# Bias rows spread over the partitions at the start, and the norms' inverse root on ScalarE

## The chip, the cores and the metric

The kernel runs on eight cores of one Trainium2 chip. Each core does one of the eight batch elements, with no traffic between cores. The time of an execution is that of its slowest core, in microseconds (us) on the device. Five queues run on a core side by side and are ordered by semaphores alone: TensorE (PE; its weight loads are PEld), VectorE (DVE), ScalarE (ACT), GpSimd (POOL) and SyncE (SP), which issues nearly all DMAs.

## The reference

Two blocks of a conditioned transformer, cut to what matters. A core has x of 112 tokens and a context of 375 tokens, 256 wide, with 16 heads of 16.

```python
# block 0: cross attention, both sides normed and modulated
xq, xkv = ada_ln(x, c, Wss_q), ada_ln(ctx, c, Wss_kv)      # (x - mu) / sqrt(var + 1e-5), scaled, shifted
q, k, v = xq @ Wq + bq, xkv @ Wk + bk, xkv @ Wv + bv
x = x + softmax(q k^T / 4) v @ Wp + bp
# block 1
m = silu(c) @ ada_w + ada_b                                # shifts, scales and two gates
h = layer_norm(x) * (1 + scale_msa) + shift_msa            # eps 1e-6
x = x + (mha(h @ qkv_w + qkv_b) @ self_o_w + self_o_b) * gate_msa
q, kv = layer_norm(x, g, b) @ q_w + q_b, ctx @ kv_w + kv_b
x = x + mha(q, k, v) @ cross_o_w + cross_o_b
h = layer_norm(x) * (1 + scale_mlp) + shift_mlp
x = x + (gelu(h @ mlp_w1 + mlp_b1) @ mlp_w2 + mlp_b2) * gate_mlp
```

All biases are drawn at random, so none can be left out.

## The kernel before

The order of each queue is written out by hand, one Python function per engine. All work of a core is one chain of small steps: 112 tokens stand on the partitions, and a matrix product has 112 to 375 columns. Float products of TensorE show as two rows each in the trace (a row count of x2 is one product).

**Head.** SyncE issues the inputs: `cols` (the conditioning and the column biases), the context in two pieces, `x`, `mod_w0`, `wkv0`, `mod_w1`, `rows` (nine rows of 256: the biases that run along the columns) and then the other weights. TensorE runs 18 filling products (`keep_warm`, L304), spreads silu(c) over the partitions (L309), runs 40 more fillers and transposes the normed context. VectorE forms the statistics of context and x, adds eps, and waits for GpSimd, which raises to the power -0.5 (`reciprocal_root`, L1134); then it writes `ctx_shift` and two thirds of the normed context, sums the modulation products (L892), modulates (L1075), and goes on to the norm of x. Keys and queries are split into three bf16 parts (high, middle, low). The parts of the keys go by DMA into `k_stack`, where each head has 96 rows; the query stack is made by TensorE with selecting products (`stack`, L368). The first scores (L382) need both.

**Cross attention** (a = 0 and a = 2; 0 is block 0, 2 the second one of block 1). Heads come in four groups. `scores` (L382) gives the maxima to VectorE (L979); GpSimd splits minus the maximum in two bf16 parts (L1155, L1157); TensorE (L392) and ScalarE (L763) append them to the query stack; `scores_t` (L403) gives transposed scores that ScalarE exponentiates (L771); `values` (L415) multiplies them with v, `output` (L429) projects, VectorE divides (L1023 to L1030) and adds to x (`residual`, L1035).

**Self attention** (a = 1). The same without stacks (L455 to L489); VectorE takes the maxima (L991) and divides (L1000 to L1007) in two halves. On GpSimd the gate is multiplied into the output weights (`fold_rows_of`, L1149) and the output's bias row (`fold_row`, L1145), and then it splits the keys of the second cross attention (L1170 to L1178), which SyncE stacks.

**Biases of rows.** A bias that runs along the columns is added by a product of a row of ones with the bias row, one row deep, which opens the accumulation: `values_bias` (L339, seven of them), `output_bias` (L424, three), the gates' (L314) and the last one's (L675). Values go from PSUM to `v` by ScalarE (`values_out`, L758).

**Norms.** `x_statistics` (bn_stats, bn_aggr, add eps) on VectorE, `x_root` on GpSimd, `x_normalized` on VectorE (L936), two transposes on TensorE (L330), modulation of one half by ScalarE (L729) and one by VectorE (L945). There are four norms of x and one of the context. Ahead of the last one ScalarE runs one tiny gelu (L871), for which its function table is loaded.

## Time and profile before

| | |
|---|---|
| median of 3 runs | 113.14 us (110.35 to 118.28) |
| profiled execution | 107.37 us |
| its span on the slowest core | 105.5 us (cores from 103.1) |
| PE busy | 90.3 us, 86% |
| DVE busy | 53.7 us, 51% |
| ACT busy | 45.3 us, 43% |
| POOL busy | 27.8 us, 26% |
| moved by DMA | 12.21 MB, nearly all before 42 us |

The span runs from the first to the last instruction of a core. "Busy" is the union of an engine's instructions; a matmul's end is modelled, so successive ones overlap in the rows. The chain of waits is followed back from the last instruction; its rows have a start, a duration on the chain and what it was. The granted clock of TensorE is 1.0 on all cores.

### The profile page before, as it was taken

Reading aid. Unit: us, or ns where it says so; the run is one execution under the profiler, and the core shown is the slowest. Engines: PE = TensorE matmul, PEld = TensorE weight load, DVE = VectorE, ACT = ScalarE, POOL = GpSimd, SP = SyncE. Lnnn points to the kernel's source line nnn. Section 1 sums busy time; section 2 is a strip of 40 time slices with the busy share of each in tenths; the row PEclk is TensorE's granted clock in tenths of the full one; section 3 lists DMA queues with packets and bytes.
Section 4 is the critical chain, followed back from the end, with each engine's and each line's share of the span. In section 5 each row is a group of like instructions: output and inputs, shape, how many; then the busy total and the mean of one; then the engine's idle time right before and its main releaser. Section 6 shows DMA issues by size and latency. Waiting matters only on the chain.

```text
span 105.5 us, 2917 instructions; the slowest of 8 cores (103.1 to 105.5 us)
## 1 busy us (share of the span) xinstructions
PE 90.3 (86%) x948; PEld 64.7 (61%) x948; DVE 53.7 (51%) x163; ACT 45.3 (43%) x98; POOL 27.8 (26%) x66
## 2 busy tenths in 40 slices
PE   0779689928979989997998999998899999799990
PEld 0679546717645646646867466696565656489960
DVE  1587798408577735342551444353977845531001
ACT  5752253412557863353234111324567887004420
POOL 6904000000204100028478500409854100020000
DMA  1779997799999894040001550000000000000001
GB/s 15 172 184 306 326 324 229 181 226 350 339 354 301 309 342 149 0 104 9 6 3 34 145 148 1 6 0 0 0 6 0 3 6 0 0 9 0 0 0 43
DMA packets 6398, 12.21 MB, mean 116 GB/s; under 512 B 850, under 2 KB 4210, under 8 KB 6127
## 3 DMA queue, kind: packets, MB, share of 16 engines
q1 hardware_dynamic: 5808, 11.65, 36.3%
q10 hardware_dynamic: 576, 0.38, 1.5%
q8 instruction: 8, 0.13, 0.5%
q14 instruction: 6, 0.05, 0.1%
HBM read 9.56 MB, written 0.11 MB: 92 GB/s over the span
## 4 chain that ended last, share of the span: by engine, by line
PE 60%; DMA 14%; DVE 9%; issue 6%; ACT 3%; SPq 2%; ACTq 1%; POOLq 1%; DVEq 1%; POOL 1%
DMA mod_w<-in_mod_w 9%; PE banks L415 7%; PE banks L403 6%; PE banks L382 5%; DMA k_stack<-k_parts 5%; PE banks L344 4%; PE banks L687 4%; PE banks L304 3%; PE banks L693 3%; PE banks L339 3%; PE banks L429 3%; DVE minus_max L979 3%; PE banks L357 2%; PE banks L482 2%; PE banks L489 2%
## 5 line engine op out<-in xcount | busy, mean ns | idle before, releaser
L979 DVE TENSOR_REDUCE minus_max<-banks 112x2 f32<-112x750 f32 x16 | 14.4, 935 | 10.4 <-PE banks L382 10.3
L771 ACT ACTIVATE prob<-banks 125x448 f32<-125x448 f32 x24 | 12.7, 544 | 6.1 <-PE banks L403 4.9
L304 PE MATMUL banks<-ident_bf 128*128 128x128 bf16 x172 | 13.0, 239 | 2.4 <-POOL ident L1186 2.4
L304 PEld LDWEIGHTS banks<-ident_bf 128*128 128x128 bf16 x172 | 11.9, 109 | 3.0 <-issue 2.7
L382 PE MATMUL banks<-k_stack,q_stack 96*112 96x375 bf16 x32 | 7.5, 331 | 3.5 <-DMA k_stack<-k_parts 1.9
L415 PE MATMUL banks<-prob,values 125*32 125x112 f32 x192 | 9.2, 269 | 0.3 <-issue 0.3
L1155 POOL CAST minus_max_parts<-minus_max 112x4 bf16<-112x4 f32 x8 | 2.4, 304 | 26.4 <-DVE minus_max L979 26.4
L1134 POOL TENSOR_TENSOR x_rstd<-x_veps,minus_half 112x1 f32<-112x1 f32 x4 | 2.2, 562 | 26.8 <-DVE x_veps L930 26.8
L403 PE MATMUL banks<-q_stack,k_stack 98*128 98x112 bf16 x96 | 8.4, 213 | 0.8 <-ACT q_stack L763 0.5
L750 ACT ACTIVATE q_stack<-banks 96x448 bf16<-96x448 f32 x8 | 4.3, 540 | 9.9 <-PE banks L368 7.7
L403 PEld LDWEIGHTS banks<-q_stack,k_stack 98*128 98x128 bf16 x96 | 5.5, 97 | 4.6 <-issue 4.2
L1149 POOL TENSOR_TENSOR w<-w,gate 128x256 f32<-128x256 f32 x8 | 5.6, 726 | 3.3 <-DVE parts_q L973 3.3
L382 PEld LDWEIGHTS banks<-k_stack,q_stack 96*112 96x112 bf16 x32 | 3.2, 129 | 5.2 <-issue 4.8
L892 DVE SCALAR_TENSOR_TENSOR mod_products<-mod_w,cond_silu_row 128x256 f32<-128x256 f32 x16 | 6.0, 416 | 0.5 <-DMA mod_w<-in_mod_w 0.4
L368 PEld LDWEIGHTS banks<-parts_q,select_q 128*96 128x96 bf16 x96 | 5.4, 123 | 1.3 <-issue 1.1
L368 PE MATMUL banks<-parts_q,select_q 128*96 128x112 bf16 x96 | 5.9, 213 | 0.1
L415 PEld LDWEIGHTS banks<-prob,values 125*32 125x32 f32 x192 | 4.1, 108 | 3.0 <-issue 1.4
L758 ACT ACTIVATE values<-banks 125x256 f32<-125x256 f32 (+1 forms) x7 | 2.7, 383 | 7.0 <-PE banks L344 7.0
L429 PE MATMUL banks<-wo,attn_t 128*112 128x256 f32 x16 | 4.9, 400 | 0.6 <-DVE attn_t L1030 0.6
L763 ACT ACTIVATE q_stack<-banks 2x448 bf16<-2x448 f32 x8 | 4.3, 537 | 1.6 <-PE banks L392 1.4
L339 PE MATMUL banks<-rows,ones 1*125 1x256 f32 (+1 forms) x14 | 4.8, 422 | 0.1
L687 PEld LDWEIGHTS banks<-x_t,w 128*128 128x128 f32 x32 | 4.4, 191 | 0.5 <-issue 0.2
(130 smaller groups left out, 159.4 us busy)
## 6 DMA issues: line engine op xcount, KB each, us to landing
mod_w<-in_mod_w SPq DMA_DIRECT2D x4, 512.0 KB, 10.3
w<-in_w SPq DMA_DIRECT2D x2, 1024.0 KB, 15.3
k_stack<-k_parts SPq DMA_DIRECT2D x20, 93.8 KB, 2.3
wo<-in_wo SPq DMA_DIRECT2D x3, 512.0 KB, 10.4
wkv<-in_wkv SPq DMA_DIRECT2D x2, 512.0 KB, 6.9
wqkv<-in_wq SPq DMA_DIRECT2D x1, 768.0 KB, 7.7
wq<-in_wq SPq DMA_DIRECT2D x2, 256.0 KB, 9.2
ada_gates<-in_ada_gates SPq DMA_DIRECT2D x1, 512.0 KB, 5.4
```

The source lines that it names most:

```text
L304: pe.matmul(ps[:, bank, 0:P], sh.ident_bf[:, :], sh.ident_bf[:, :], start=True, stop=True)
L339: pe.matmul(ps[0:KEYS[a], V_BANKS[a][t], 0:C], sh.ones[0:1, 0:KEYS[a]], row(sh, f"bv{a}"), start=True, stop=False)
L368: last = pe.matmul(ps[0:DEEP, STACK_BANK[what, g], j * T:(j + 1) * T], sh.sel[:, head % HC, w, :], sh.parts[what][:, m, w, :], start=w == ...
L382: last = pe.matmul(ps[0:T, SCORE + 2 * u + j, 0:L], sh.q_st[0:DEEP, h, :], sh.k_st[a][0:DEEP, h, 0:L], start=True, stop=True)
L403: last = pe.matmul(ps[:, SCORE_T + n % 2, j * T:(j + 1) * T], sh.k_st[a][:, h, t * KT:t * KT + P], sh.q_st[:, h, :], start=True, stop=True)
L415: last = pe.matmul(ps[j * E:(j + 1) * E, PV, 0:T], sh.v[a][:, t, g * GH + j, :], sh.prob[n % NPROB][0:KT, j * T:(j + 1) * T], start=t == 0 ...
L429: last = pe.matmul(ps[0:T, OUT_BANK[a], 0:C], sh.ot[:, g, 0:T], sh.wo[a][:, g, :], start=False, stop=g == NG - 1)
L687: last = pe.matmul(ps[:, HID_BANKS[m % len(HID_BANKS)], 0:T], sh.w1[:, c, m * P:(m + 1) * P], sh.xt[1][:, c, :], start=c == 0, stop=c == C ...
L771: act.activation(sh.prob[n % NPROB][0:KT, :], ps[0:KT, SCORE_T + n % 2, 0:GH * T], ACT.Exp, scale=SCALE).then_inc(sg.exp_done, 1)
L892: dve.scalar_tensor_tensor(sh.product[:, o, :], sh.mod_w[i][:, o, :], 1.0, sh.silu_row[:, :], ALU.mult, ALU.mult, accum_out=sh.mod_raw[:, ...
L979: dve.tensor_reduce(sh.nmax[:, h:h + 2], ps[0:T, SCORE + 2 * u:SCORE + 2 * u + 2, 0:L], AX_X, ALU.max, negate=True).then_inc(sg.max_done, 1)
L1149: pool.tensor_tensor(weights[:, k, :], weights[:, k, :], sh.gate[i][:, :], ALU.mult).then_inc(sg.gate_folded, 1)
```

## The change

1. The bias rows are spread over the partitions once, early. The DMA of `rows` is issued ahead of that of `x`. Three products of a row of ones with two bias rows each (1 x 512) stand behind the spread of silu(c), and 20 of the 40 fillers are left. ScalarE copies each result to `spread_rows`. The keys wait for the third copy, since the banks are used again.
2. `values_bias` and `output_bias` are gone; the first product of each accumulation starts it. GpSimd adds the values' bias to `v` for the cross attentions (`values_biased`) and the output's bias to x between a norm and its residual (`x_biased`); in the self attention VectorE adds it as it takes the values out of PSUM (`self_values_out`), in place of ScalarE, ahead of its last maximum. The self attention's output bias is multiplied by the gate in its spread form.
3. The root is exp(-0.5 ln(var + eps)) on ScalarE, two instructions at a place in its queue; the eps addition on VectorE and the power on GpSimd are gone. The tiny first exponential becomes a logarithm. The last tiny gelu moves behind the last norm's root and ScalarE's half of the modulation.
4. Order: the second cross attention's values products are all done before its norm; the second gate moves from ahead of that norm's transposes to behind the queries' projection, where 6 fillers are left of 24, and two banks of the query stack are swapped; GpSimd's foldings of `w2` lie between the parts of the maxima, and start after the additions.

The diff, cut to its core:

```diff
+    def spread_rows():
+        for i, bank in enumerate(SPREAD_BANKS):
+            pe.matmul(ps[:, bank, 0:2 * C], sh.ones[0:1, :], sh.rows[0:1, i * 2 * C:(i + 1) * 2 * C], start=True, stop=True).then_inc(sg.spread_psum, 1)
...
     silu_on_all_partitions()
-    keep_warm(START_BANK, 40)
+    pe.wait_ge(sg.rows_in, 16)
+    pe.wait_ge(sg.ones_set, 1)
+    spread_rows()
+    keep_warm(START_BANK, 20)
     context_transposes()
...
+    pe.wait_ge(sg.spread_done, 3)
     keys(0, 0, 0)
...
     project("q2", 1)
-    keep_warm(IDLE_SCORE_BANK, 24)
+    gate(1)
+    keep_warm(IDLE_SCORE_BANK, 6)
+    pe.wait_ge(sg.v_copied, 2 * NT)
+    stack("q2", 0)
     pe.wait_ge(sg.gate_read, 2)
-    stack("q2", 0)
...
+    def context_root():
+        act.wait_ge(sg.eps_set, 2)
+        act.wait_ge(sg.ctx_aggr, NT)
+        act.activation(sh.ctx_ln[:, :], sh.ctx_mv[:, :, 1], ACT.Ln, bias=sh.eps[0:KT, 0:1]).then_inc(sg.ctx_ln, 1)
+        act.wait_ge(sg.ctx_ln, 1)
+        act.activation(sh.ctx_rstd[:, :], sh.ctx_ln[:, :], ACT.Exp, scale=-0.5).then_inc(sg.ctx_rstd, 1)
+
+    def x_root(n):
+        act.wait_ge(sg.x_aggr, n + 1)
+        if n > 0:
+            act.wait_ge(sg.xn_done, n)
+        act.activation(sh.ln[:, :], sh.mv[:, 1:2], ACT.Ln, bias=sh.eps[0:T, 1:2] if n else sh.eps[0:T, 0:1]).then_inc(sg.x_ln, 1)
+        act.wait_ge(sg.x_ln, n + 1)
+        act.activation(sh.rstd[:, :], sh.ln[:, :], ACT.Exp, scale=-0.5).then_inc(sg.x_rstd, 1)
...
+    for i, bank in enumerate(SPREAD_BANKS):
+        act.wait_ge(sg.spread_psum, i + 1)
+        act.activation(sh.spread[:, i * 2 * C:(i + 1) * 2 * C], ps[:, bank, 0:2 * C], ACT.Copy).then_inc(sg.spread_done, 1)
+    context_root()
     act.wait_ge(sg.ctx_shift, 1)
...
+    x_root(3)
+    x_modulated(3)
     act.activation(sh.warm_gelu[:, :], sh.ones[:, 0:1], ACT.Gelu_apprx_tanh).then_inc(sg.gelu_loaded, 1)
-    x_modulated(3)
...
+    def self_values_out():
+        dve.wait_ge(sg.v_psum, NT + 1)
+        dve.wait_ge(sg.spread_done, 3)
+        dve.tensor_tensor(sh.v[1][:, 0, :, 0:D], ps[0:T, SELF_V_BANK, 0:C].rearrange("p (h d) -> p h d", d=D),
+                          spread(sh, "bv1", T).rearrange("p (h d) -> p h d", d=D), ALU.add).then_inc(sg.v1_done, 1)
...
+    def values_biased(a, t):
+        pool.wait_ge(sg.v_copied, a // 2 * NT + t + 1)
+        v = sh.v[a][:, t, :, 0:D]
+        pool.tensor_tensor(v, v, spread(sh, f"bv{a}", KT).rearrange("p (h d) -> p h d", d=D), ALU.add).then_inc(sg.v2_done if a else sg.v0_done, 1)
+
+    def x_biased(a):
+        pool.wait_ge(sg.xn_done, a + 1)
+        if a == 1:
+            pool.wait_ge(sg.row_folded, 1)
+        pool.tensor_tensor(sh.x[:, :], sh.x[:, :], spread(sh, f"bo{a}", T), ALU.add).then_inc(sg.x_biased, 1)
```

Three places of the queues. Here a float product is one row, and only lines of the program tell before and after apart. First ScalarE's queue in the head, from the copy of silu(c) to its part of the normed context. Before:

```order
L825 ACTIVATE cond_silu_row<-banks 128x256
L827 ACTIVATE ctx_norm<-ctx_tokens,ctx_shift,ctx_rstd 125x256
L831 ACTIVATE ctx_norm_t<-banks,mod 128x375
L734 ACTIVATE k_parts<-banks,cols 128x375
L729 ACTIVATE x_t<-banks,mod 128x112
```

and in the changed kernel:

```order
L846 ACTIVATE cond_silu_row<-banks 128x256
L849 ACTIVATE spread_rows<-banks 128x512 x3
L730 ACTIVATE ctx_ln<-ctx_mv,eps 125x3
L732 ACTIVATE ctx_rstd<-ctx_ln 125x3
L852 ACTIVATE ctx_norm<-ctx_tokens,ctx_shift,ctx_rstd 125x256
L738 ACTIVATE x_ln<-x_mv,eps 112x1
L740 ACTIVATE x_rstd<-x_ln 112x1
L857 ACTIVATE ctx_norm_t<-banks,mod 128x375
```

The context's root stands behind three copies that wait for TensorE; on TensorE the three broadcasts stand where 20 fillers were.

Second, TensorE's queue from the second self attention product with v to the query stack of the second cross attention. Before:

```order
L339 MATMUL banks<-rows,ones 125x256
L489 MATMUL banks<-wo,attn_t_pair 112x256 x2
L344 MATMUL banks<-wkv,ctx_t 125x256 x2
L314 MATMUL banks<-rows,ones 128x256
L316 MATMUL banks<-ada_gates,cond_silu 128x256 x2
L339 MATMUL banks<-rows,ones 125x256
L330 MATMUL banks<-ident,x_norm 128x112 x2
L304 MATMUL banks<-ident_bf 128x128 x12
L357 MATMUL banks<-x_t,wq 128x112 x4
L304 MATMUL banks<-ident_bf 128x128 x24
L368 MATMUL banks<-parts_q,select_q 96x112 x24
```

and in the changed kernel:

```order
L501 MATMUL banks<-wo,attn_t_pair 112x256 x2
L359 MATMUL banks<-wkv,ctx_t 125x256 x4
L317 MATMUL banks<-ident_bf 128x128 x4
L348 MATMUL banks<-ident,x_norm 128x112 x2
L317 MATMUL banks<-ident_bf 128x128 x12
L372 MATMUL banks<-x_t,wq 128x112 x4
L327 MATMUL banks<-rows,ones 128x256
L329 MATMUL banks<-ada_gates,cond_silu 128x256 x2
L317 MATMUL banks<-ident_bf 128x128 x6
L383 MATMUL banks<-parts_q,select_q 96x112 x24
```

The bias products are gone, two values products have come forward, and the gate (a bias row and two products) stands between the projection and the stack.

Third, GpSimd's queue in the second cross attention. Before:

```order
L1149 TENSOR_TENSOR w<-w,gate 128x256 x5
L1155 CAST minus_max_parts<-minus_max 112x4
L1157 TENSOR_TENSOR minus_max_parts<-minus_max,minus_max_parts 112x4
L1149 TENSOR_TENSOR w<-w,gate 128x256 x3
L1155 CAST minus_max_parts<-minus_max 112x4
```

and in the changed kernel:

```order
L1190 TENSOR_TENSOR x_tokens<-x_tokens,spread_rows 112x256
L1184 TENSOR_TENSOR values<-values,spread_rows 125x16x16 x3
L1200 CAST minus_max_parts<-minus_max 112x4
L1202 TENSOR_TENSOR minus_max_parts<-minus_max,minus_max_parts 112x4
L1194 TENSOR_TENSOR w<-w,gate 128x256 x2
L1200 CAST minus_max_parts<-minus_max 112x4
L1202 TENSOR_TENSOR minus_max_parts<-minus_max,minus_max_parts 112x4
L1194 TENSOR_TENSOR w<-w,gate 128x256 x2
```

Four additions come first, and the eight foldings lie two, two, three and one behind the four groups' parts.

## Rows read from the trace of the kernel before

**Rows 1.** The page: chain by engine; two groups (busy us, mean ns | idle)
```profile
PE 60%; DMA 14%; DVE 9%; issue 6%; ACT 3%; SPq 2%; ACTq 1%; POOLq 1%; DVEq 1%; POOL 1%
...
L771 ACT ACTIVATE prob<-banks 125x448 f32<-125x448 f32 x24 | 12.7, 544 | 6.1 <-PE banks L403 4.9
...
L1149 POOL TENSOR_TENSOR w<-w,gate 128x256 f32<-128x256 f32 x8 | 5.6, 726 | 3.3 <-DVE parts_q L973 3.3
```

**Rows 2.** Spans and granted clocks of the two slowest cores
```profile
core 4: 105.5 us, clock 1.000
core 5: 104.0 us, clock 1.000
```

**Rows 3.** Timeline of core 1, head (start us, us, engine, line, operation)
```profile
5.92 1.19 PE L309 MATMUL banks<-ident,cond_silu 128*128 128x128 f32 x4 [1.42 <-DVE cond_silu L888]
6.91 4.47 PE L304 MATMUL banks<-ident_bf 128*128 128x128 bf16 x40
...
9.02 0.16 DVE L916 SCALAR_TENSOR_TENSOR ctx_shift<-ctx_mv,ctx_rstd 125x3 f32<-125x3 f32 x1 [0.22 <-POOL ctx_rstd L1134]
...
22.07 0.65 PE L382 MATMUL banks<-k_stack,q_stack 96*112 96x375 bf16 x3
```

**Rows 4.** Timeline of core 5, from the context's norm to the first scores
```profile
10.52 0.16 DVE L916 SCALAR_TENSOR_TENSOR ctx_shift<-ctx_mv,ctx_rstd 125x3 f32<-125x3 f32 x1 [0.23 <-POOL ctx_rstd L1134]
...
14.06 1.50 PE L334 MATMUL banks<-ctx_norm_t,wkv 128*128 128x375 f32 x4 [1.29 <-DVE ctx_norm_t L1075]
...
16.13 0.44 ACT L729 ACTIVATE x_t<-banks,mod 128x112 f32<-128x112 f32 x1
...
22.65 0.81 PE L382 MATMUL banks<-k_stack,q_stack 96*112 96x375 bf16 x4
```

**Rows 5.** Chain of core 4 in order of time (start us, us, what)
```profile
17.71 5.73 DMA k_stack<-k_parts
...
23.57 0.51 PE banks L382 x2
...
39.36 0.61 PE banks L424 x2
...
69.29 1.34 PE banks L304 x24
...
97.05 0.43 PE banks L693 x2
```

**Rows 6.** Timeline of core 4, the second norm's root
```profile
45.49 0.18 DVE L928 BATCH_NORM_AGGREGATE x_mv<-x_stats 112x2 f32<-112x6 f32 x1
...
46.14 0.54 POOL L1134 TENSOR_TENSOR x_rstd<-x_veps,minus_half 112x1 f32<-112x1 f32 x1 [10.86 <-DVE x_veps L930]
...
46.86 0.41 DVE L936 TENSOR_SCALAR x_norm<-x_tokens,x_mv,x_rstd 112x256 f32<-112x256 f32 x1 [0.93 <-POOL x_rstd L1134]
```

**Rows 7.** Timeline of core 4, TensorE: first fillers, bias products, gate
```profile
6.90 3.39 PE L304 MATMUL banks<-ident_bf 128*128 128x128 bf16 x40
...
52.71 0.65 PE L339 MATMUL banks<-rows,ones 1*112 1x256 f32 x2
...
62.18 0.69 PE L339 MATMUL banks<-rows,ones 1*125 1x256 f32 x2
...
65.34 1.13 PE L316 MATMUL banks<-ada_gates,cond_silu 128*128 128x256 f32 x4
```

**Rows 8.** Timeline of core 4, ScalarE around the last norm
```profile
88.27 1.28 ACT L871 ACT_TABLE_LOAD   x1
...
94.80 0.44 ACT L729 ACTIVATE x_t<-banks,mod 128x112 f32<-128x112 f32 x1 [5.03 <-PE banks L330]
96.26 1.25 ACT L875 ACTIVATE hidden<-banks,cols 128x112 f32<-128x112 f32 x3 [1.02 <-PE banks L687]
```

**Rows 9.** Timeline of core 4, VectorE's multiplication in the two divisions
```profile
58.36 0.57 DVE L1004 TENSOR_TENSOR scaled_blocks<-pv_blocks,block_rden 128x112 f32<-128x112 f32 x1
...
61.78 0.28 DVE L1004 TENSOR_TENSOR scaled_blocks<-pv_blocks,block_rden 128x112 f32<-128x112 f32 x1
```

More of the change, by code:

```diff
@@ L417, in values, with output @@
         last.then_inc(sg.pv_psum, 1)
-    def output_bias(a):
-        if a == 1:
-            pe.wait_ge(sg.self_max, GH)
-        else:
+    def output(a, g):
+        if g == 0:
             pe.wait_ge(sg.max_done, PAIRS * (a // 2 + 1))
-        pe.matmul(ps[0:T, OUT_BANK[a], 0:C], sh.ones[0:1, 0:T], row(sh, f"bo{a}"), start=True, stop=False)
-    def output(a, g):
         pe.wait_ge(sg.ot_done, a // 2 * (NG + 2) + g + 1)
-        last = pe.matmul(ps[0:T, OUT_BANK[a], 0:C], sh.ot[:, g, 0:T], sh.wo[a][:, g, :], start=False, stop=g == NG - 1)
+        last = pe.matmul(ps[0:T, OUT_BANK[a], 0:C], sh.ot[:, g, 0:T], sh.wo[a][:, g, :], start=g == 0, stop=g == NG - 1)
         if g == NG - 1:
@@ L632, in tensor_program @@
     values_of_context(2, 0, 1)
-    values_bias(2, 1)
     self_output(1, 0)
     self_output(1, 1)
-    values_of_context(2, 1, 0)
-    values_of_context(2, 1, 1)
-    gate(1)
-    values_bias(2, 2)
+    for t in (1, 2):
+        for c in range(CH):
+            values_of_context(2, t, c)
+    keep_warm(IDLE_SCORE_BANK, 4)
     x_transposes(2)
@@ L845, in scalar_program @@
     cross_attention(0)
-    for m in range(CH):
-        key_high(2, m)
-        key_full(m)
+    key_high(2, 0)
+    key_full(0)
+    key_high(2, 1)
+    x_root(1)
+    key_full(1)
     gate_out(0)
@@ L1058, in vector_program @@
     dve.memset(sh.seed[:, :], 0.0).then_inc(sg.seed_set, 1)
+    for i in range(2):
+        dve.memset(sh.eps[:, i:i + 1], EPS[i]).then_inc(sg.eps_set, 1)
     dve.memset(sh.scaled[:, :, D:E], 0.0).then_inc(sg.self_pads_set, 1)
@@ L1104, in vector_program @@
         self_odd_queries(m)
-    for i in range(GH):
+    for i in range(GH - 1):
         self_maximum(i)
+    self_values_out()
+    self_maximum(GH - 1)
     dve.wait_ge(sg.out_psum, 1)
@@ L1197, in gpsimd_program @@
     pool.wait_ge(sg.pads_set, 2)
[L1198 to L1204 removed]
+    pool.wait_ge(sg.low, SPLIT_NO["q0", 1] + 1)
+    pool.wait_ge(sg.spread_done, 3)
+    x_biased(0)
+    values_biased(0, 0)
+    values_biased(0, 1)
+    maximum_parts(0, 0)
+    maximum_parts(0, 1)
+    values_biased(0, 2)
     maximum_parts(0, 2)
     maximum_parts(0, 3)
[L1207 removed]
     pool.wait_ge(sg.xn_done, 2)
```

141 lines of the change are left out of this document (68 added, 73 removed).

## The prediction, as it was made

> **What bounds the kernel now.** I read the page first: TensorE's own work makes 60% of the chain that ended last, so this is a chain through TensorE that is handed over to the other engines and back [rows 1]. Time on TensorE between two hand-overs therefore counts, if no other engine ends later. Then the cores: core 4 ends at 105.5 us, core 5 second at 104.0, and the page is core 4's [rows 2]. Then the chain of core 4 in order of time. It says why that core is last: a transfer into the key stack, issued at 17.7, lands 5.73 us later, and the first scores start at 23.57 [rows 5]. Cores 1 and 5 start them at 22.07 and 22.65 [rows 3, 4]. From there core 5 needs 104.0 - 22.65 = 81.35 us and core 4 needs 82.0. So two parts are to be priced: the head up to the first scores, and the 81.35 us behind it.
>
> **The head gets longer.** The changed TensorE queue does the three broadcasts (1 row by 512 float columns each) where half of the 40 filling products stood, and the ScalarE queue does three copies of 128x512 ahead of the root of the context norm. So the root, the normalization, the modulation and the keys all wait for the third copy. The price hangs on TensorE's clock. On core 1 the 40 products of 128 columns from 6.91 on take 4.47 us, 0.11 each, while 24 of the same later take 1.34, 0.056 each [rows 3, 5]. The granted clock is 1.0 in both; by pace the first stretch is at the 1.2 GHz level and the later at 2.4. At the fast level a float product over 256 columns costs 0.43 (97.05) to 0.61 (39.36) [rows 5]. Three in a row over 512 columns follow the first: 0.86 each fast and 1.7 slow, in all 2.6 or 5.1. Core 1 shows no fast stretch before 11.1, so it pays about 5.1: broadcasts from 6.9 to 12.0. The copy of 448 columns takes 0.54 [rows 1], 512 are 0.6: done at 12.8. Logarithm and exponential of three columns are not in this trace; each lies between nothing and the 0.44 of x_t's 112 columns [rows 8]; I take 0.2 each, nearer to the small size, and 0.1 for each hand-over. ctx_shift then starts at 13.4, where it started at 9.02 on core 1 and 10.52 on core 5 [rows 3, 4].
>
> Behind it VectorE hardly stalls on core 5: 5.61 us from ctx_shift to x_t, 6.52 more to the first scores [rows 4]. 13.4 + 5.6 + 6.5 = 25.5. Of the two bias products removed there (0.62 each) the first hides behind the low part of the queries and the second partly behind the landing of the key stack, so I take 0.4 off: first scores at **25.1** on every core with the slow pace. That is 3.0 later than core 1, 2.5 than core 5, but only 1.5 than core 4, whose late landing has no successor: its stack transfers go out about three microseconds later, when the weights ahead of them are in. The earlier transfer of the rows is 9 KB; x and the modulation weights behind it come one issue later (0.3) and are needed later still: nothing.
>
> **Behind the first scores, in order.** (a) First layer: two bias products leave the chain. The one of the output is worth its 0.61 [rows 5]; the one of the last values chunk only 0.35, since ScalarE's copy of the maxima then ends last. **-0.95.** The additions on GpSimd cost one fold each (0.73 for 128x256 [rows 1]) in time it spends waiting. (b) Self attention: four bias products, the first at 52.71 and the last at 62.18 [rows 7]. Their rows have 0.65 and 0.69 with modelled ends; I take 0.62 each, near the 0.61 of the output's. VectorE's addition (0.4) takes the place of ScalarE's copy; the maximum it is put ahead of is needed later. Following the queue to the second half's outputs I find 2.3 of the 2.5. The root saves only 0.1: ScalarE does it behind the second key part, and the gate products end just ahead of the transposes. Against it, GpSimd's key splitting starts 1.2 later and now meets both divisions: the same VectorE multiplication takes 0.57 at 58.36 under a GpSimd cast and 0.28 at 61.78 alone [rows 9]. I take 0.3 (0 to 1.0). **-2.1.** By the Trainium skill's page "SBUF — State Buffer", section "Who interferes with whom", a VectorE instruction with two SBUF inputs contends with a GpSimd instruction that reads SBUF, and the later one waits for all of the other. That is what row 58.36 looks like; by the rule both divisions could lose up to a splitting step each.
>
> (c) Second cross attention, up to its first scores. A root now: x_mv ends at 45.67 and x_norm starts at 46.86, 1.19 with GpSimd's 0.54 between [rows 6]. By ScalarE I take 0.8: 0.4 less (between 0 and 0.7). But the gate of the last layer (1.7 with its bias row) and six fillers (0.33) stand where 24 fillers took 1.34: 0.7 more, all ahead of the query stack [rows 5, 7]. **+0.3.** (d) The rest of that layer: the last values products are gone from it (worth 0.6), the output bias 0.6; GpSimd's folds of w2 now lie between the maxima's parts, three ahead of the last ones, and meet VectorE's modulation sums: 0.25 lost (0 to 0.9). **-0.95.** (e) Last norm and MLP: root -0.35. The load of the gelu table, 1.28, was done at 88.27, seven microseconds ahead of need; now it stands behind x_t, which ended at 95.24, and the first hidden activation ran at 96.26 [rows 8]. It becomes 0.1 later than before though x_t is 0.35 earlier, and TensorE feels 0.2 of that. **-0.15.**
>
> **Sum.** -0.95 - 2.1 + 0.3 - 0.95 - 0.15 = -3.85. 25.1 + 81.35 - 3.85 = 102.6, with 0.2 for the scatter between cores 102.8. The profiled execution took 107.37 for a span of 105.5, so 1.87 lie around it: 104.7, that is **2.7 us or 2.5% less**. The runs shown have a median of 113.14 and go from 110.35 to 118.28, all above the profiled one. I carry the 2.7 over: **110.4**. Note what it is made of: against core 5, an ordinary core, the kernel gains 1.2 us only.
>
> **Rivals.** *The fast pace comes early* (0.20). Core 4's 40 fillers took 3.39 in place of 4.47, so they sped up near 9 us [rows 3, 7]; if that is so on all cores, the broadcasts end at 10.5, the first scores start at 23.7 and 1.4 more is gained: 109.0. Against it: one core that stays slow sets the time, and core 1 does to 11.1 at least. *The pace stays slow into the keys* (0.15), because the broadcasts use one row of the array, or the breaks about them are longer. The keys' products (1.50 for the first half on core 5 [rows 4]), their second half and the queries' would double. It breaks even when 2.7 us of such fast work has turned slow, about at the end of the keys; with the queries and what is next it is 3.5 more: 113.9, slower than before. For it: nothing in the trace shows one-row products alone. Against: core 5 runs its keys fast at 14.06, after breaks too. *Port collisions* (0.15): 1.0 in (b) and 0.9 in (d) instead of 0.55, and ones in (a) that I have at nothing, 1.5 to 2 in all: 112. *Hidden anyway* (0.03): ScalarE and VectorE end last behind each removed product; only the head changes: 114.3. *Table switches* (0.02): if logarithm and exponential were in two tables, each of five roots would cost two loads of 1.28 [rows 8], some 10 us in the chain: 120. The changed program as built has two loads, at the start and ahead of the gelu, as before. The Trainium skill's "ScalarE: Activation LUTs", section "Table sets: the hidden batching unit", names a set that holds both functions; by it no root loads anything.
>
> **Chances.** The forecast has 0.45. 2% is about what a measurement of this kernel can tell, here 2.3 us, so the forecast at 2.7 with an error of 1 is split 0.28 beyond it and 0.17 within. Faster: 0.28 + 0.17 of the first rival = 0.45. Slower: a third of the slow pace, 0.05, with 0.03 of collisions, 0.01 of hidden work and 0.02 of the tables = 0.11. Within: 0.44. The range goes from 106.1 (the lowest run shown, less the 4.1 of the early pace, rounded down) to 113.9 (the slow pace).
>
> **What would show it.** First scores at 25 on most cores, the third broadcast ending near 12, ctx_shift near 13.4: head right. x_norm less than 0.9 behind x_mv: roots right. A first self residual some 2.3 nearer to its norm: (b). VectorE multiplications of twice their time under GpSimd's splitting: port collisions. The gelu table load between x_t and the hidden rows: (e). It is wrong if the first scores start before 24 or after 26.5, or if the stretch behind them is not between 76.5 and 79 on an ordinary core.

## The result, and the profile after

The changed kernel takes **111.72 us** (median of 20 executions, 110.11 to 113.05), the kernel before 110.12 beside it (20 executions, 106.68 to 119.02). The ratio of comparable executions is **1.034, 95% interval 1.027 to 1.042: slower**. It was forecast 2.5% faster. The ratio leaves out executions in which one die lagged at a lower granted TensorE clock or which took over 1.5% longer than the kernel's fastest; the medians of all executions are only 1.5% apart.

The profiled execution took 111.09 us for a span of 109.3. Its page is of core 3. First the cores, which answer to [rows 2]:

```profile
core 0: 105.0 us, clock 1.000
core 1: 105.0 us, clock 1.000
core 2: 105.0 us, clock 1.000
core 3: 109.3 us, clock 0.969
core 4: 104.3 us, clock 1.000
core 5: 105.2 us, clock 1.000
core 6: 106.2 us, clock 1.000
core 7: 104.0 us, clock 1.000
```

Two things are to be told apart. Seven cores at full clock end at 104.0 to 106.2, where an ordinary core of before ended at 103.1 to 104.0: about 1.2 later, where the forecast had 102.6 to 102.8. The eighth has a granted clock of 0.969 and ends 4 us behind them.

The page's chain (by engine) and three groups, to be held against [rows 1] (busy us, mean ns | idle before, releaser):

```profile
PE 59%; DVE 15%; issue 9%; ACT 7%; DMA 6%; ACTq 1%; DVEq 1%
...
L791 ACT ACTIVATE prob<-banks 125x448 f32<-125x448 f32 x24 | 12.9, 544 | 5.1 <-PE banks L418 4.5
...
L1190 POOL TENSOR_TENSOR x_tokens<-x_tokens,spread_rows 112x256 f32<-112x256 f32 x3 | 2.2, 723 | 27.7 <-DVE parts_q L1001 27.6
...
L336 PE MATMUL banks<-rows,ones 1*128 1x512 f32 x6 | 5.5, 1083 | 0.0
```

It is still a chain through TensorE, but VectorE's share of it has risen from 9 to 15%. GpSimd's additions cost 0.72 each, as forecast, in time it spent waiting. The head of core 1, chain in order of time (start, us, what), answers to [rows 3]:

```profile
5.88 1.20 PE banks L322 x4
7.08 5.41 PE banks L336 x6
12.49 2.25 PE banks L317 x20
14.73 1.25 PE banks L342 x6
15.99 1.28 PE banks L317 x12
...
17.43 1.50 PE banks L352 x4
```

The broadcasts (L336) take 5.41 us, at the 1.2 GHz level as forecast. But behind them the 20 fillers that were kept take 2.25 more, at 0.11 each, so at the same slow level, and the context transposes (L342) 1.25. In the timeline the transposes start at 14.53 where they started at 11.17 on that core: TensorE's queue binds here, and not the norm's root, which is ready at 13.8:

```profile
L945 DVE SCALAR_TENSOR_TENSOR ctx_shift<-ctx_mv,ctx_rstd x1: 163/163/163, 13.8 to 13.8; 125x3 f32<-125x3 f32 x1
```

The first scores follow at 25.49 on core 1 and at 25.3 to 26.7 on all:

```profile
25.49 0.82 PE L397 MATMUL banks<-k_stack,q_stack 96*112 96x375 bf16 x4
```

By stretches, between the same milestones, on cores at full clock (us; a residual counts from the start of VectorE's addition):

| stretch | before, core 1 | after, core 7 | after, core 1 | forecast change |
|---|---|---|---|---|
| start to first scores | 22.07 | 25.55 | 25.49 | +3.0 |
| to the first residual (a) | 20.34 | 19.32 | 20.37 | -0.95 |
| to the second residual (b) | 19.68 | 18.10 | 18.11 | -2.1 |
| to the second layer's scores (c) | 8.24 | 8.46 | 8.47 | +0.3 |
| to the third residual (d) | 18.98 | 18.40 | 18.40 | -0.95 |
| to the end (e) | 14.17 | 14.19 | 14.19 | -0.15 |

Core 1 loses in (a) all that was gained. The waits ahead of the transposed scores (L418) of core 3 show where:

```profile
42.49 0.45 PE L418 MATMUL banks<-q_stack,k_stack 98*128 98x112 bf16 x4 [1.17 <-ACT prob L791]
```

TensorE sits idle 1.17 us there (1.01 on core 1, 0.4 to 0.8 on five others, under 0.35 on core 7; no core of before has it). And behind that, core 3's clock falls (TensorE, its weight loads, VectorE, ScalarE, GpSimd, then PEclk, DMA share, GB/s):

```profile
36.00:40.00 4.00, 3.59 (x64) 2.31 (x63) 3.03 (x11) 3.26 (x9) 0.39 (x2) 1.00 0.97 326
40.00:44.00 4.00, 2.83 (x34) 1.59 (x38) 1.68 (x8) 2.12 (x5) 0.00 (x0) 0.83 1.00 333
44.00:48.00 4.00, 4.00 (x34) 2.85 (x30) 1.03 (x4) 0.00 (x0) 0.00 (x0) 0.75 0.58 197
48.00:52.00 4.00, 3.68 (x14) 1.90 (x12) 1.45 (x4) 2.92 (x8) 0.02 (x1) 1.00 0.28 72
52.00:56.00 4.00, 3.37 (x16) 3.29 (x16) 1.16 (x4) 1.09 (x3) 3.86 (x6) 0.61 0.01 2
```

The granted clock goes to half (1.2 GHz) twice, each time right behind an idle stretch of TensorE: 1.17 us at 42.5 and 0.76 at 52.6, the wait for the norm. Such a stretch isn't always followed by a drop: core 6 stood 1.21 us ahead of its first scores and core 1 1.01 us at 41.3, and both kept a granted clock of 1.0. The DMA share also tells that the weights are still being transferred at 44; their bulk goes out behind the key stack, which is now 3 us later.

Of the cores of all executions of the changed kernel 57 in 160 show a granted clock of 0.99 or less; of the kernel before, beside the experiments, 71 in 216. So the drops were there before, in nearly the same share of cores (36% and 33%), and every one of the 20 and of the 27 executions had at least one; only the profiled execution of the kernel before had none.

### The profile page after: what moved, and what is told of

Read it like the earlier page. It is cut to its first block, busy times and chain, and to the rows that moved or that the text cites. A ratio compares the mean times of both kernels' runs of the same rounds, so it can differ in the third digit from the quotient of the medians.

```text
span 109.3 us, 2859 instructions; the slowest of 8 cores (104.0 to 109.3 us)
## 1 busy us (share of the span) xinstructions
PE 91.3 (84%) x900; PEld 64.5 (59%) x900; DVE 54.4 (50%) x161; ACT 48.7 (45%) x110; POOL 31.2 (29%) x69
## 4 chain that ended last, share of the span: by engine, by line
PE 59%; DVE 15%; issue 9%; ACT 7%; DMA 6%; ACTq 1%; DVEq 1%
PE banks L418 5%; PE banks L336 5%; PE banks L352 5%; PE banks L432 5%; PE banks L397 5%; PE banks L317 5%; DMA k_stack<-k_parts 4%; PE banks L693 3%; PE banks L699 3%; PE banks L441 3%; PE banks L449 3%; DVE minus_max L1007 3%; PE banks L383 2%; ACT q_stack L783 2%; PE banks L407 2%
## 5 line engine op out<-in xcount | busy, mean ns | idle before, releaser
L317 PE MATMUL banks<-ident_bf 128*128 128x128 bf16 x138 | 11.3, 245 | 2.4 <-POOL ident L1231 2.4
L317 PEld LDWEIGHTS banks<-ident_bf 128*128 128x128 bf16 x138 | 9.9, 111 | 4.7 <-issue 4.2
L418 PE MATMUL banks<-q_stack,k_stack 98*128 98x112 bf16 x96 | 8.5, 214 | 2.6 <-ACT prob L791 1.2
L1190 POOL TENSOR_TENSOR x_tokens<-x_tokens,spread_rows 112x256 f32<-112x256 f32 x3 | 2.2, 723 | 27.7 <-DVE parts_q L1001 27.6
L418 PEld LDWEIGHTS banks<-q_stack,k_stack 98*128 98x128 bf16 x96 | 5.5, 97 | 6.3 <-issue 5.9
L1194 POOL TENSOR_TENSOR wo<-wo,gate 128x256 f32<-128x256 f32 x4 | 2.8, 725 | 14.1 <-ACT gate L814 14.1
L441 PE MATMUL banks<-wo,attn_t 128*112 128x256 f32 x16 | 6.1, 469 | 0.8 <-DVE attn_t L1064 0.8
L922 DVE SCALAR_TENSOR_TENSOR mod_products<-mod_w,cond_silu_row 128x256 f32<-128x256 f32 x16 | 6.7, 466 | 0.0
L755 ACT ACTIVATE k_parts<-banks,cols 128x375 bf16<-128x375 f32 x4 | 2.3, 576 | 7.6 <-PE banks L352 7.6
L336 PE MATMUL banks<-rows,ones 1*128 1x512 f32 x6 | 5.5, 1083 | 0.0
L1200 POOL CAST minus_max_parts<-minus_max 112x4 bf16<-112x4 f32 x8 | 3.3, 414 | 7.2 <-DVE minus_max L1007 7.2
```

What stands on the lines that cost most here:

```text
L317: pe.matmul(ps[:, bank, 0:P], sh.ident_bf[:, :], sh.ident_bf[:, :], start=True, stop=True)
L336: pe.matmul(ps[:, bank, 0:2 * C], sh.ones[0:1, :], sh.rows[0:1, i * 2 * C:(i + 1) * 2 * C], start=True, stop=True).then_inc(sg.spread_psum, 1)
L418: last = pe.matmul(ps[:, SCORE_T + n % 2, j * T:(j + 1) * T], sh.k_st[a][:, h, t * KT:t * KT + P], sh.q_st[:, h, :], start=True, stop=True)
L441: last = pe.matmul(ps[0:T, OUT_BANK[a], 0:C], sh.ot[:, g, 0:T], sh.wo[a][:, g, :], start=g == 0, stop=g == NG - 1)
L922: dve.scalar_tensor_tensor(sh.product[:, o, :], sh.mod_w[i][:, o, :], 1.0, sh.silu_row[:, :], ALU.mult, ALU.mult, accum_out=sh.mod_raw[:, ...
L1194: pool.tensor_tensor(weights[:, k, :], weights[:, k, :], sh.gate[i][:, :], ALU.mult).then_inc(sg.gate_folded, 1)
```

## The experiments

Theory H: the head costs 3 us and more on every core, the rest gains. Theory D: transfers that meet the key stack or the instruction fetch leave TensorE idle. Theory G: the granted clock falls behind such idle time. Rivals: the missing bias products and fillers let the clock fall (C), or ScalarE's roots and late table load eat the gain (R). "Ordinary cores" below are those with a granted clock above 0.99 in all executions of a kernel, and their mean end; the last column counts the others. Experiments 1 to 4, 5 to 8 and 9 to 12 ran on three chips, each with the kernel before beside them, in which 12 of 56, 25 of 56 and 34 of 104 cores were not ordinary.

| kernel | median, lowest (us) | ratio to before (95%) | ordinary cores end | first scores, profile | clock 0.99 or less |
|---|---|---|---|---|---|
| before | 110.12, 106.68 | 1 | 103.8 | 21.7 to 23.6 | 71 of 216 |
| changed | 111.72, 110.11 | 1.034 (1.027 to 1.042) | 105.0 | 25.3 to 26.7 | 57 of 160 |
| 1 rows spread by DMA | 109.81, 108.67 | 1.006 (0.982 to 1.031) | 101.2 | 22.1 to 27.4 | 24 of 32 |
| 2 head alone | 114.37, 114.04 | 1.055 (1.030 to 1.079) | 108.2 | 25.7 to 27.1 | 14 of 32 |
| 3 bias alone, GpSimd's roots | 111.29, 109.59 | 1.018 (0.986 to 1.050) | 105.7 | 24.7 to 26.2 | 14 of 32 |
| 4 roots alone | 117.70, 114.01 | none given | 103.9 | 21.3 to 23.0 | 18 of 32 |
| 5 changed, late weights held | 107.81, 106.95 | 0.981 (0.971 to 0.992) | 104.7 | 25.4 to 26.7 | 5 of 32 |
| 6 as 5, more fillers | 109.85, 106.94 | 0.975 (0.968 to 0.983) | 104.7 | 25.4 to 26.8 | 6 of 32 |
| 7 DMA spread, two groups, fillers | 111.53, 107.14 | none given | 101.4 | 20.5 to 22.7 | 23 of 48 |
| 8 before, two groups | 105.82, 105.50 | 0.964 (0.958 to 0.971) | 103.4 | 21.2 to 22.1 | 1 of 32 |
| 9 DMA spread, three groups | 104.73, 104.38 | 0.952 (0.936 to 0.968) | 101.3 | 21.1 to 23.2 | 7 of 32 |
| 10 as 9, more fillers | 104.99, 103.10 | 0.945 (0.906 to 0.984) | 101.0 | 21.3 to 22.5 | 9 of 40 |
| 11 changed, three groups | 108.43, 107.89 | 0.985 (0.967 to 1.004) | 104.9 | 25.3 to 27.8 | 5 of 32 |
| 12 as 8, again | 108.68, 105.80 | 0.967 (0.957 to 0.976) | 103.5 | 21.4 to 23.6 | 22 of 96 |

### 1. The rows spread by DMA, the old head

```diff
-    spread_rows()
-    keep_warm(START_BANK, 20)
+    keep_warm(START_BANK, 40)
...
+    sp.dma_start(sh.spread[:, 0:2 * C], ins["rows"][0:1, 0:2 * C].broadcast_to([P, 2 * C])).then_inc(sg.spread_done, 16)
```

> The changed kernel with its head put back: the bias rows are spread by two DMA transfers from DRAM (the first layer's two rows behind the query weights, the other four ahead of the second layer's), TensorE has its 40 fillers again, ScalarE no copies, and keys wait for no copy. Theory H (the three broadcasts at TensorE's 1.2 GHz level cost 3 to 3.5 us on every core, the rest of the change gains 2): first scores near 22.5 as before, ordinary cores end near 101.5, the slowest near 103 to 104, about 4 us under the changed kernel and 2% under the kernel before. Rival C (the bias products and fillers that are gone let TensorE's granted clock drop on some core in most executions, wherever the rows come from): the ordinary cores end near 101.5 all the same, but some core shows a granted clock of 0.94 to 0.98 and ends 4 us later, so the time falls by 3 at most and is near that of the kernel before.

Both came out in part. Core 6 ran at full clock throughout and ended at 101.0, 4 us ahead of the changed kernel's ordinary cores, as theory H had it. But in all executions only 8 cores of 32 kept their clock. The chain of core 0:

```profile
17.75 9.54 DMA k_stack<-k_parts
27.29 0.14 issue
27.43 1.47 PE banks L392 x4
```

A key stack transfer landed 9.54 us after its issue, among the weights and 768 KB more of spread rows. TensorE stood 6.44 us ahead of these scores, and from 26 on its clock was 0.5. On seven cores the idle time here was 2.3 to 6.4 us and the clock fell in it or just behind it; on core 6 it was 0.89 and the clock stayed at 1.0. So the head costs what H says, and D is a second, larger matter.

### 2. The changed head alone

```diff
-    keep_warm(START_BANK, 40)
+    spread_rows()
+    keep_warm(START_BANK, 20)
```

All bias products and GpSimd's roots stay; nothing reads the spread rows.

> The kernel before with the changed head alone: rows transferred early, three broadcasts by TensorE with 20 fillers, three copies by ScalarE, keys that wait for the third; nobody reads the spread rows, all bias products and GpSimd's roots stay. Theory H: first scores near 25.3 on all cores (they were at 21.7 to 23.6), ordinary cores end near 107, 3 to 3.4 us later than in the kernel before (103.1 to 104.0), and the idle time of TensorE ahead of a transposed score product near 41 to 42 us, seen in the changed kernel, is there too, since the bulk of the weights comes 3 us later. Rival C (the clock drops come from the missing bias products): all granted clocks stay at 1.0 here. If clocks of 0.93 to 0.98 show here too, the head alone causes them.

Ordinary cores end at 108.2, 4.4 later than those of before (103.8), a microsecond more than expected. A stall is there too, on four cores (0.83 to 1.10 us at 42), but ahead of the products of the probabilities with v (L424) and not of the transposed scores; two of them drop to half clock there, at 42 and 43 us, and a third at the next wait, at 51. With every bias product in place the clocks fall all the same, on 14 cores of 32, so the missing bias products are not needed for it (rival C). From this kernel to the changed one the ordinary cores gain 108.2 - 105.0 = 3.2: that is what bias additions and ScalarE's roots are worth together, against the 3.85 forecast.

### 3. The bias change with GpSimd's roots

```diff
-        act.activation(sh.rstd[:, :], sh.ln[:, :], ACT.Exp, scale=-0.5).then_inc(sg.x_rstd, 1)
+        reciprocal_root(sh.rstd[:, :], sh.veps[:, :], 1, T).then_inc(sg.x_rstd, 1)
```

> The changed kernel with GpSimd's roots (power) and the early gelu table load put back; the bias rows are spread and added as changed. The predicted worth of ScalarE's roots is 0.4 + 0.35 + 0.1 behind the first scores, less 0.2 for the late gelu load: 0.65 us, and in the head at most the 0.5 that the root now stands behind the third copy, which is hidden behind TensorE's fillers if those bind (transposes at 14.5 as in the changed kernel). So: 0.5 to 1.0 us slower than the changed kernel behind the first scores. Rival R (the late table load and the extra work on ScalarE eat the gain): the same time within 0.3 us.

0.7 slower than the changed kernel on ordinary cores (105.7 to 105.0), and by milestones of core 1 a little more: 18.54, 8.76 and 14.53 in stretches (b), (c), (e), against 18.11, 8.47 and 14.19. Put down to the root alone that is 0.43, 0.29 and 0.34, where 0.5 to 1.0 in all was expected. But two waits are in it, on all cores, that the kernel before, with the same roots, lacks: in (b) x_norm starts 1.53 behind the end of x_mv, where it was 1.19, and in (e) VectorE stands 0.46 between x_stats and x_mv, where it was 0.10. Less these, ScalarE's roots with the late table load are worth 0.1, 0.3 and nothing. What the two waits come from is not shown, and so rival R is not refuted here. In this head the place of the root doesn't matter, since TensorE's queue binds (transposes at 14.56).

### 4. The roots alone

```diff
-        reciprocal_root(sh.rstd[:, :], sh.veps[:, :], 1, T).then_inc(sg.x_rstd, 1)
+        act.activation(sh.ln[:, :], sh.mv[:, 1:2], ACT.Ln, bias=...).then_inc(sg.x_ln, 1)
+        act.activation(sh.rstd[:, :], sh.ln[:, :], ACT.Exp, scale=-0.5).then_inc(sg.x_rstd, 1)
```

> The kernel before with the norms' roots by ScalarE alone (logarithm and exponential, gelu table load behind the last modulation); bias products, head and fillers as before. Theory: 0.65 us gained behind the first scores, 0.2 to 0.4 in the head: about 0.9 us faster than the kernel before, all granted clocks 1.0 as in its profile. Rival R: within 0.3 us. If granted clocks below 1.0 show here or in the kernel before, the drops belong to neither the bias products nor the head.

The rival holds for the ordinary cores: 103.9 against 103.8. On core 2 the wait from the end of x_mv to x_norm is 0.91 in place of 1.19, but 0.24 and 0.34 are given back: the step from x_norm to the second layer's scores takes 6.05 for 5.81 in the kernel before, and the one from the last x_norm to the last residual 9.45 for 9.11, which is the late table load. Clocks below 1.0 are frequent here, and deepest where a transfer was late. Core 3:

```profile
24.00:28.00 4.00, 2.95 (x23) 1.64 (x20) 1.49 (x2) 2.33 (x5) 0.62 (x4) 1.00 1.04 297
28.00:32.00 4.00, 2.91 (x22) 1.65 (x22) 2.46 (x3) 0.85 (x2) 0.65 (x2) 0.67 0.95 278
32.00:40.00 8.00, 8.00 (x88) 4.61 (x88) 4.20 (x17) 4.52 (x10) 1.04 (x3) 0.50 1.02 338
40.00:48.00 8.00, 8.00 (x68) 4.49 (x69) 2.49 (x11) 2.40 (x5) 0.00 (x0) 0.50 0.18 70
```

1.67 us of idle time at 28.7, then 20 us at half clock: 112.2 where an undisturbed core ends at 103.5. The head and the bias products are both as before here, so the drops belong to neither.

### 5. Late weights held back in the changed kernel

```diff
+    sp.wait_ge(sg.x_done, 1)
     sp.dma_start(sh.wo[2][:, :, :], ins["wo2"]).then_inc(sg.wo2_in, 16)
```

> The changed kernel with the last five weight transfers (3.25 MB, from the second cross attention's output weights on) held back until the first residual is written, near 46 us; none of these weights is read before 67 us. Theory D (TensorE's idle 0.4 to 1.2 us ahead of the transposed scores at 41 to 42 us comes from the weight transfers, which now run to 45 us over a fetch of its instructions at 38 to 41): that idle time goes on every core, and the clock drops that begin at 41 to 43 us with it; ordinary cores end 0.5 us earlier, near 104.4. The drops behind the 0.75 us of idle time at 50 us may remain, so that the slowest core gains 1 us or so. Rival S (the idle time is a wait for another engine's result): it stays as it is.

Theory D. No core has idle time of 0.35 us or more ahead of the transposed scores any more. Core 3 again, DMA share 0.01 where it was 1.00:

```profile
36.00:40.00 4.00, 3.74 (x64) 2.29 (x62) 2.93 (x11) 3.25 (x9) 0.39 (x2) 1.00 0.39 128
40.00:44.00 4.00, 3.85 (x58) 2.59 (x59) 2.10 (x10) 2.18 (x5) 0.00 (x0) 1.00 0.01 4
44.00:48.00 4.00, 4.00 (x15) 2.29 (x14) 1.75 (x6) 1.80 (x5) 0.00 (x0) 1.00 0.00 0
```

One line takes the changed kernel from 111.72 to 107.81, and its ratio to the kernel before from 1.034 to 0.981. Ordinary cores gain little (104.7; 104.4 was expected): the gain is in the drops. Cores with a fallen clock go from 57 in 160 to 5 in 32, where the kernel before has 25 in 56 on the same chip; the one in the profile begins at 50, behind the 0.75 us wait for the norm. That the stall is a late instruction fetch is inferred: one starts at 37.7 to 40.0 us in the DMA records of all cores, latest on the core with the longest stall, and no engine's result is outstanding; but core 7, without a stall, has one at 37.7, and core 1, with 1.01 us, at 37.9. It was not separated from other causes by a run.

### 6. More fillers at the two waits for the norm

```diff
+    keep_warm(6, 12)
...
-    keep_warm(IDLE_SCORE_BANK, 4)
+    keep_warm(IDLE_SCORE_BANK, 20)
```

> As the kernel with the transfers held back, and with fillers where TensorE waits for the norms behind the two residuals: 12 ahead of the self attention's queries (idle 0.75 us there before) and 20 in place of 4 ahead of the transposes of the second cross attention (idle 1.0). Theory G (the granted clock falls to 0.5 for 3 to 20 us behind an idle time of TensorE of 0.7 us or more, as in all traces so far, and not for want of bias products): nearly no core shows a granted clock under 0.99 behind 40 us, the slowest core ends within 1.5 us of the ordinary ones, and the time falls to 107.5 to 108.5. Rival N (the drops come without regard to TensorE's idle time): as many cores as before show them (36 in 100 of the changed kernel's), and the time stays at 110 to 112.

Undecided between theory G and rival N. Two of four executions had no fallen clock at all (106.94 and 107.11, as theory G has it), the two others had fallen clocks on four and on two cores of the second die (114.44, 112.59).

### 7. DMA spread with protected key stack, first try

```diff
     for m in range(CH):
         stack_keys(0, m)
+    sp.dma_start(sh.mod_w[MOD_MSA][:, :, :], ins["mod_w2"]).then_inc(sg.mod_w2_in, 16)
+    sp.dma_start(sh.ctx_t[:, :, :], ins["ctx_t"]).then_inc(sg.ctx_t_in, 16)
```

The two transfers stood ahead of the key stack's. The hold of experiment 5 and the fillers of 6 are in it too.

> Bias rows spread by DMA with the old head (40 fillers, no copies), ScalarE's roots and additions as changed, and three changes of order: the modulation weights and the transposed context behind the first layer's key stack transfers, the last five weights held back until the first residual, and the fillers of the kernel before this one. Theory D: the key stack's transfers land 2 to 4 us after their issue in place of 3 to 11 in the kernel with DMA spreading alone, so that TensorE's idle time of 2.3 to 6.4 us ahead of the scores is gone, first scores near 21.5 to 22.5 and ordinary cores end near 101; by G few clock drops: 103.5 to 105, which beats both kernels by 3% or more. If the transfer of the first two rows (256 KB) still crowds the key stack, first scores are at 23 or later.

A miss in the time. First scores came at 20.5 to 22.7 and ordinary cores ended at 101.4, as expected, but the clocks fell on half of the cores. Core 2, the second scores:

```profile
L813 ACTq DMA_DIRECT2D k_stack<-k_parts x3: 572/1016/1107, 18.0 to 21.5; - x3
...
DMA to landing us min/median/max: 2.4/3.3/7.7
...
29.36 0.82 PE L392 MATMUL banks<-k_stack,q_stack 96*112 96x375 bf16 x4 [2.01 <-DMA k_stack<-k_parts]
```

ScalarE issues two of the six transfers of each half. Its last went out at 21.5, a moment behind the weights that SyncE had sent on, and landed 7.7 us later. The clock fell to 0.5 some 2.5 us after the wait had ended, and stayed there from 32 to 45.6. The order within one queue protects nothing that another queue issues.

### 8 and 12. The kernel before, with the order of transfers alone

The same two moves and the hold of experiment 5, nothing else.

> The kernel before with the order of transfers alone: modulation weights and transposed context behind the first key stack's transfers, the last five weights held back until the first residual. Theory D: first scores 0 to 0.5 us earlier, no late landing such as core 4's 5.7 us, no idle time of 1 us or more ahead of scores, fewer clock drops (21 of 100 cores show one now): ordinary cores end near 103.3, the slowest near 104.5, time 106 to 107.5 where it is 107 to 118 now. Rival: the drops are as frequent as before, and the time keeps its spread up to 118.

> The kernel before in protected order (two groups) once more, as the yardstick on the same chip: 105.5 to 106.3 as measured, ordinary cores 103.35. The DMA-spread kernel should be 1.5 to 2.3 us under it, the changed kernel in protected order 0.7 to 1.1 over it.

The first time it took 105.82 (105.50 to 106.28) and one core in 32 dropped:

```profile
core 0: 103.5 us, clock 1.000
core 1: 103.2 us, clock 0.998
...
core 7: 102.4 us, clock 0.999
```

On another chip the yardstick was less steady, 108.68 (105.80 to 110.69), 22 cores in 96. The ratio agrees (0.967 and 0.964), and executions near 118 are gone; but drops of 3.4 us behind 0.43 to 0.75 us of idle time remain, and the cores that drop are hardly rarer than in the kernel before beside it (34 in 104). What the order spares there are the deepest: the worst core is 5.2 us behind the ordinary ones, and 13 us in the kernel before.

### 9 and 10. DMA spread, three groups of transfers, without and with more fillers

```diff
+    sp.wait_ge(sg.k0_stacked1, 16 * NTERMS)
     sp.dma_start(sh.mod_w[MOD_MSA][:, :, :], ins["mod_w2"]).then_inc(sg.mod_w2_in, 16)
...
+    sp.wait_ge(sg.st_psum, UNITS)
     sp.dma_start(sh.wq[1][:, :, :], ins["wq1"]).then_inc(sg.wq1_in, 16)
```

> DMA-spread bias rows, old head, ScalarE's roots and the additions as changed, no added fillers; the transfers in three groups: nothing behind the key stack's transfers until they have all landed (near 24 us), then modulation weights, transposed context, gates, second keys and values and the other four spread rows; the self attention's weights and wq2 only when the last transposed scores of the first layer are done (near 37 us); the rest at the first residual. Theory D: no idle time of TensorE above 1 us ahead of scores (the kernel with two groups had 1.7 to 2.2 us on three cores, where a ScalarE-issued stack transfer landed 7.6 us after its issue behind two weight transfers, and 1.2 to 1.4 us at 37 us on two), at most one core in ten with a granted clock under 0.99; ordinary cores end at 100.5 to 101.5, the slowest at 102 to 103, time 103.5 to 105. If the drops are as frequent as in the kernel with two groups (half of all cores), the landings were not their cause, and the time is 107 to 112.

> As the kernel before this one, with the fillers at the two waits for x_norm (12 and 16 more). Theory G (a granted clock of 0.5 follows idle time of TensorE of some 0.7 us or more): no drop at 46 to 50 us any more; 0 to 0.5 us faster than without the fillers. Rival W (more filling work makes the deep drops of whole dies more frequent: two of four executions of the earlier kernel with these fillers had granted clocks of 0.85 to 0.95 on cores 4 to 7): two or more executions of five with such a die.

104.73 and 104.99: both under the kernel before by some 5% (0.952 and 0.945), and under the changed one by 7 us. In the profile of the second all eight cores end at 100.2 to 101.5, with granted clocks of 0.996 or more.

The idle time of 1.7 to 2.2 us ahead of the cross attention's scores is gone (the longest is 1.05). But seven cores of 32 drop in experiment 9, where one in ten was expected. Two of them are in its profile: one at 45, at the end of the 0.75 us wait, and one at 51.6, behind 1.36 us ahead of the product that brings in the self attention's maxima (L479). There GpSimd's first folding waits for `wo`, which is now sent late, and the parts of the maxima come behind it. With fillers no core of the profile drops. Between the two the times don't decide, and no execution showed a whole die falling, so rival W got no support either.

### 11. The changed kernel, three groups of transfers

The same edit to the changed kernel, TensorE's head kept.

> The changed kernel, its TensorE head kept, with the transfers in the three groups. Against the kernel before in protected order this is the change alone without crowded transfers: ordinary cores there end at 103.35. Theory H (the broadcasts cost 3.3 us up to the first scores, everything behind gains 2.5 at most): first scores near 25.3, ordinary cores at 104.0 to 104.5, so 0.7 to 1.1 us slower than the kernel before in protected order, 106.5 to 107.5 in all. Rival (the loss of the changed kernel was transfers and clock drops only): ordinary cores at 102.7, as predicted at first, and faster than the kernel before in protected order.

Theory H. Ordinary cores end at 104.9, 1.4 later than the kernel before in protected order (103.5 on that chip, with two groups and not three), against 0.7 to 1.1 expected; the rival's 102.7 is out. In the medians the two are level all the same (108.43 and 108.68), as fewer cores drop here, 5 in 32 to 22 in 96. One unwelcome effect is in the 104.9: the self attention's output weights, released late, hold GpSimd's folding up on two cores, and by it the parts of the maxima (TensorE idle 0.57 and 1.14 at 55 us).

## Why the prediction was wrong, step by step

It forecast -0.85 against core 1 (+3.0 up to the first scores, -3.85 behind them) and -2.7 in the time; the cores came out 0.5 to 1.5 later, and the time longer. Four steps failed: the terms (b) and (d) of the gain, the length of the head, the term of nothing for the transfers behind it, and the carrying over of core 4's lateness. Its own signs say so too: on two cores the first scores start after 26.5, the stretch behind them is 78.5 to 79.5 where 79 was the limit, and the self residual is 1.5 nearer to its norm, not 2.3.

**Head, +3.0 to 25.1: mechanism right, size short.** The broadcasts ran slow and ended at 12.5 (12.0 foretold), the third copy and ctx_shift came at 13.8 (13.4). But the step took ScalarE's copies and the root as what the context waits for, and left the 20 fillers and the transposes behind the broadcasts out: they are 3.5 us at the slow pace, and set the transposes to 14.5. 25.3 to 26.7 in place of 25.1. The later ones wait for the key stack, whose transfers I had said would have no late successor.

**(a) -0.95.** Measured -1.02 on core 7, right where nothing interferes. On the seven others a stall of 0.4 to 1.2 us took some or all of it; with the late weights held back (experiment 5) (a) is 19.3 to 19.6 on all eight cores. "The earlier transfer ...: nothing" was said of the rows; that the whole bulk of weights moves 3 us towards the scores with the head was not considered, and holding the last of it back (experiment 5) takes the ratio to the kernel before from 1.034 to 0.981.

**(b) -2.1: the path was wrong.** Measured -1.57. The prediction followed TensorE's queue and took 2.3 of the 2.5 of four bias products off. From the first product with v to the residual there were three of them, some 1.86 us, and 1.17 was gained (8.38 to 7.21, on all cores at full clock); ahead of it one, and 0.31 was gained (7.17 to 6.86). In the kernel before, TensorE's own products fill the time of VectorE's divisions. The chain of its core 4 (start, us, what):

```profile
60.77 1.05 PE banks L489 x4
61.82 0.43 PE banks L344 x2
62.25 0.62 PE banks L339 x2
62.87 1.05 PE banks L489 x4
```

Without the bias products VectorE ends last. The chain of core 1 of the changed kernel goes through both divisions, from 58.58 to 62.50:

```profile
55.32 0.49 PE banks L364 x2
...
55.98 0.43 DVE values L1020
56.41 0.35 issue
56.76 0.58 PE banks L494 x8
...
59.41 0.85 DVE scaled_blocks L1038
...
61.70 0.29 DVE scaled_blocks L1038
62.08 0.42 DVE attn_t_pair L1041
...
62.64 1.10 PE banks L501 x4
```

VectorE's addition to the values stands on the chain with its hand-over of 0.35; TensorE is idle 0.55 for it, where it was idle 0.43 for ScalarE's copy. And the first multiplication under GpSimd's key splitting takes 0.85, three times the 0.29 of the second, which begins between two of GpSimd's instructions, and 0.28 above the 0.57 of [rows 9]: the collision cost what was put down for it (0.3), and for one division, not both. The Trainium skill's page "SBUF — State Buffer", section "Who interferes with whom", was cited for this; the trace agrees in so far as a VectorE instruction of two inputs lengthened beside GpSimd.

**(c) +0.3** was +0.23. The root behind the second residual, timeline of core 1, against [rows 6]:

```profile
65.03 0.18 DVE L957 BATCH_NORM_AGGREGATE x_mv<-x_stats 112x2 f32<-112x6 f32 x1
...
65.36 0.30 ACT L738 ACTIVATE x_ln<-x_mv,eps 112x1 f32<-112x1 f32 x1 [0.29 <-DVE x_mv L957]
65.75 0.20 ACT L740 ACTIVATE x_rstd<-x_ln 112x1 f32<-112x1 f32 x1
...
66.13 0.41 DVE L964 TENSOR_SCALAR x_norm<-x_tokens,x_mv,x_rstd 112x256 f32<-112x256 f32 x1 [0.92 <-ACT x_rstd L740]
```

From the end of x_mv to x_norm 0.92, where 0.8 was foretold and 1.19 was before: 0.27 gained, not 0.4; so the new order cost 0.5 and not 0.7.

**(d) -0.95** was -0.58. Experiment 2 has this stretch at 19.43, 0.45 above the kernel before though none of its instructions differ there, and the changed kernel is 1.03 under that. Against experiment 2, then, the term is right, and against the kernel before it is not. What costs the 0.45, and whether the changed kernel pays it too, stays open.

**(e) -0.15** was +0.02: the root gives 0.28, not 0.35, and the late table load takes 0.31 (9.42 for 9.11 from x_norm to the last residual), not 0.2.

**Sum and baseline.** Behind the first scores -2.95 at best and -1.9 on core 1 for -3.85; with the head +3.4. That makes +0.5 to +1.5 against core 1, where -0.85 was foretold. And the 2.7 carried to the median rested on core 4's late key stack, one execution's chance event. I named that ("against core 5 ... 1.2 us only") and still counted 1.5 as gain. Each of the 20 executions of the changed kernel and the 27 of the kernel before beside the experiments has a core with a fallen clock, so the slowest core is nearly always slowed by something of this kind. No rival had it: of those named, the slow pace reached only the fillers and transposes, up to 17.3; the keys ran at 1.50 for the first half, the same as in [rows 4]. That the time stayed inside 106.1 to 113.9 owes nothing to the mechanism: the upper bound was made for slow keys. (110.35 less 4.1 is 106.25, so the lower bound was 0.1 off; nothing hangs on it.)

The measured ratio, 3.4%, is above the 1.2% between ordinary cores, while the medians of all executions are 1.5% apart. The share of fallen cores doesn't tell the two kernels apart; but the lightest cases do: the kernel before reaches down to 106.68 and the changed one to 110.11. Why the changed kernel misses the light cases is shown only in part: the stall at 41 to 42 us, seen on seven of eight cores, is a cause that the kernel before lacks in its profile (experiments 2 and 5).

## What to carry to other kernels

A broadcast on TensorE ahead of the first real work is paid at whatever clock the head runs at, together with all that stands behind it in the queue; broadcasting the same rows by DMA took it off the path and left a gain of 2.5 us on ordinary cores (experiments 1 and 9; 2.2 against experiment 12). Work taken off TensorE pays only as long as TensorE ends last: ask what VectorE does meanwhile before a product is counted as gained. Before a change is priced by the slowest core, ask whether that core's lateness belongs to the program or to the execution. And when a stage moves by some microseconds, follow the bulk transfers behind it: here the order of the transfers moved both kernels by 3 to 5% (experiments 5, 8, 11 and 12), more than the change between ordinary cores.

## What the runs showed of the hardware

- The granted clock fell to 0.50 for 3.4 to 20.5 us, in idle stretches of TensorE or up to 2.5 us behind them: 6.44 us (experiment 1), 1.67 (4), 2.01 (7), 1.17 and 0.76 (changed kernel), and after as little as 0.43 (12). Most such stretches were not followed by it: 1.21 and 1.01 us in the changed kernel's profile, and the 0.75 us wait for the norm on all cores in that of the kernel before.
- In the 27 executions of the kernel before that stand beside the experiments, cores with a fallen clock ended 0.4 to 13 us behind the ordinary ones, half of them by 3.6 or more.
- A key stack transfer of 94 KB landed after 2.2 us at best and after 9.5 among weights and broadcasts (experiment 1).
- ScalarE's logarithm of 112x1 took 0.30 and its exponential 0.20; GpSimd's power took 0.54 [rows 6].
